# Closing steps of three passes moved beside the fourth pass, in a layer of recurrent attention and a ternary feed-forward block

## The edit

1. The last 16 pieces of w2 (48 to 63) are read twice: once among pieces 16 to 47, one for every two of these, for the sum of absolute values alone, and once in their place, for their signs alone. VectorE's sums are all taken before the third pass is evicted.
2. The round trip of the mean through HBM is issued behind the read of piece 49.
3. From piece 53 on the read queue takes the reads of two v behind each piece, and ScalarE two silus and two stores behind the signs of each piece from 54 on. v = 0 to 21 are so interleaved, with 4 buffers for the values and 2 each for s and x; v = 24 to 31 have buffers of their own for s and x.
4. Pieces 60 to 63 are multiplied tile by tile, where before each piece went over all tiles.

```diff
+    ORDER2 = []
+    for q in range(64):
+        ORDER2.append((q, True, q < 48))
+        if 16 <= q < 48 and q % 2:
+            ORDER2.append((48 + (q - 16) // 2, False, True))
+    SIGNS2 = [sum(s for _, s, _ in ORDER2[:i + 1]) for i in range(len(ORDER2))]
+    SUMS2 = [sum(a for _, _, a in ORDER2[:i + 1]) for i in range(len(ORDER2))]
+    PLACE2 = {q: i for i, (q, sign, _) in enumerate(ORDER2) if sign}
+    LAST_SUM = max(i for i in range(len(ORDER2)) if ORDER2[i][2])
+    def sums_upto(q):
+        return [i for i in range(PLACE2[q] + 1) if ORDER2[i][2]]
+    def f2_tile_end(db, t):
+        return 8 * (16 * db + 15) + t + 1 if db < 3 else 8 * 60 + 4 * (t + 1)
...
-        zb = [sb(f"zb{i}", (126 + 2 * i) * KB, 512, F32) for i in range(8)]
-        sin = [sb(f"sin{i}", (70 + 2 * i) * KB, 512, F32) for i in range(6)]
-        xin = [sb(f"xin{i}", (82 + 2 * i) * KB, 512, F32) for i in range(6)]
+        zb8 = [sb(f"zb{i}", (126 + 2 * i) * KB, 512, F32) for i in range(8)]
+        zb = zb8[:4]
+        sin = [sb(f"sin{i}", (134 + 2 * i) * KB, 512, F32) for i in range(2)]
+        xin = [sb(f"xin{i}", (138 + 2 * i) * KB, 512, F32) for i in range(2)]
+        sin8 = [sb(f"sin8_{i}", (70 + 2 * i) * KB, 512, F32) for i in range(8)]
+        xin8 = [sb(f"xin8_{i}", (86 + 2 * i) * KB, 512, F32) for i in range(4)]
...
+        def s_place(v):
+            return sin[v % 2] if v < 24 else sin8[v - 24]
+        def x_place(v):
+            return xin[v % 2] if v < 24 else xin8[v - 24] if v < 28 else (sin + xin)[v - 28]
+        def s_ready(v):
+            return (s_in[v % 2], 16 * (v // 2 + 1)) if v < 24 else (s8_in[v - 24], 16)
+        def x_ready(v):
+            return (xf_in[v % 2], 16 * (v // 2 + 1)) if v < 24 else (x8_in[v - 24], 16)
...
-            for q in range(64):
-                if q >= 3:
-                    e.wait_ge(sgn2, q - 2)
-                    e.wait_ge(abs2, q - 2)
-                e.dma_start(out=w2f[q % 3][:], in_=w2_hbm[q]).then_inc(w2_in[q % 3], 16)
-                if q == 8:
+            def final_loads(v):
+                db, t = v // 8, v % 8
+                if v == 0:
+                    for i in range(8):
+                        e.wait_ge(S2_out[i], 16 * 3)
+                if db < 3:
+                    if v >= 4:
+                        e.wait_ge(o_out[v % 4], 16 * (v // 4))
+                    e.dma_start(out=zb[v % 4][:], in_=S2_hbm[v]).then_inc(z_in[v % 4], 16)
+                    if v >= 2:
+                        e.wait_ge(ms_done, v - 1)
+                elif v == 24:
+                    e.wait_ge(sgn2, 64)
+                e.dma_start(out=s_place(v)[:], in_=s_hbm[v]).then_inc(s_ready(v)[0], 16)
+                if 2 <= v < 24:
+                    e.wait_ge(ax_done, v - 1)
+                if v == 28:
+                    e.wait_ge(ax_done, 24)
+                e.dma_start(out=x_place(v)[:],
+                            in_=x_hbm[TOWN + t * 128:TOWN + (t + 1) * 128, db * 512:(db + 1) * 512]
+                            ).then_inc(x_ready(v)[0], 16)
+            vs = list(range(24))
+            for i, (q, sign, summed) in enumerate(ORDER2):
+                if i >= 3:
+                    e.wait_ge(sgn2, SIGNS2[i - 3])
+                    e.wait_ge(abs2, SUMS2[i - 3])
+                e.dma_start(out=w2f[i % 3][:], in_=w2_hbm[q]).then_inc(w2_in[i % 3], 16)
+                if i == 8:
                     e.wait_ge(q2_done, 64)
+                    for j in range(3):
+                        e.wait_ge(s_out[j], 16 * (11, 11, 10)[j])
                     e.dma_start(out=b2B[:], in_=b2B_hbm).then_inc(b2_in, 16)
-
-            e.wait_ge(al2_v, 1)
-            e.dma_start(out=al2_hbm.rearrange("o p -> p o"), in_=alphas[:, 81:82]).then_inc(al2_out, 16)
-            e.wait_ge(al2_out, 16)
-            e.dma_start(out=al2B[:], in_=al2_hbm.broadcast_to([128, 128])).then_inc(al2_in, 16)
-            e.wait_ge(sgn2, 64)
-            e.wait_ge(abs2, 64)
-            for i in range(3):
-                e.wait_ge(s_out[i], 16 * (11, 11, 10)[i])
-            for i in range(8):
-                e.wait_ge(S2_out[i], 16 * 3)
-            for v in range(32):
-                db, t = v // 8, v % 8
-                b, b6 = v % 8, v % 6
-                if db < 3:
-                    if v >= 8:
-                        e.wait_ge(o_out[b], 16 * (v // 8))
-                    e.dma_start(out=zb[b][:], in_=S2_hbm[v]).then_inc(z_in[b], 16)
-                if v >= 6:
-                    e.wait_ge(ms_done, v - 5)
-                e.dma_start(out=sin[b6][:], in_=s_hbm[v]).then_inc(s_in[b6], 16)
-                if v >= 6:
-                    e.wait_ge(ax_done, v - 5)
-                e.dma_start(out=xin[b6][:], in_=x_hbm[TOWN + t * 128:TOWN + (t + 1) * 128, db * 512:(db + 1) * 512]
-                            ).then_inc(xf_in[b6], 16)
-            for b in range(8):
-                e.wait_ge(o_out[b], 16 * 4)
+                if i == LAST_SUM + 2:
+                    e.wait_ge(al2_v, 1)
+                    e.dma_start(out=al2_hbm.rearrange("o p -> p o"), in_=alphas[:, 81:82]).then_inc(al2_out, 16)
+                    e.wait_ge(al2_out, 16)
+                    e.dma_start(out=al2B[:], in_=al2_hbm.broadcast_to([128, 128])).then_inc(al2_in, 16)
+                if sign and q >= 53:
+                    for v in vs[2 * (q - 53):2 * (q - 53) + 2]:
+                        final_loads(v)
+            for v in range(22, 32):
+                final_loads(v)
+            for b in range(4):
+                e.wait_ge(o_out[b], 16 * 8)
...
+            def store_out(v):
+                e.wait_ge(ax_done, v + 1)
+                e.dma_start(out=out_hbm[(v % 8) * 128:(v % 8 + 1) * 128, (v // 8) * 512:(v // 8 + 1) * 512],
+                            in_=zb[v % 4][:]).then_inc(o_out[v % 4], 16)
+            def silu(v):
+                e.wait_ge(fz_done, v + 1)
+                e.activation(out=zb[v % 4][:], in_=zb[v % 4][:], func=AF.Silu).then_inc(si_done, 1)
             for db in range(4):
                 for q in range(16 * db + 5, min(64, 16 * db + 21)) if db else range(2, 21):
-                    e.wait_ge(w2_in[q % 3], 16 * (q // 3 + 1))
+                    i = PLACE2[q]
+                    e.wait_ge(w2_in[i % 3], 16 * (i // 3 + 1))
                     if q < 6:
                         e.wait_ge(q2_done, 64)
                     else:
                         e.wait_ge(f2_done, 8 * (q - 5))
-                    e.activation(out=sg2[q % 6][:], in_=w2f[q % 3][:], func=AF.Sign).then_inc(sgn2, 1)
+                    e.activation(out=sg2[q % 6][:], in_=w2f[i % 3][:], func=AF.Sign).then_inc(sgn2, 1)
+                    if q >= 54:
+                        for v in (2 * (q - 54), 2 * (q - 54) + 1):
+                            silu(v)
+                            if v >= 2:
+                                store_out(v - 2)
                 if db < 3:
                     for t in range(1, 8, 2):
                         v = 8 * db + t
-                        e.wait_ge(f2_done, 8 * (16 * db + 15) + t + 1)
+                        e.wait_ge(f2_done, f2_tile_end(db, t))
                         if v >= 8:
                             e.wait_ge(S2_out[v % 8], 16 * (v // 8))
                         else:
                             for i in range(2):
                                 e.wait_ge(s_out[i], 16 * 11)
-                        e.activation(out=zb[v % 8][:], in_=bank(t), func=AF.Copy).then_inc(ev2_act, 1)
-
-            def store_out(v):
-                e.wait_ge(ax_done, v + 1)
-                e.dma_start(out=out_hbm[(v % 8) * 128:(v % 8 + 1) * 128, (v // 8) * 512:(v // 8 + 1) * 512],
-                            in_=zb[v % 8][:]).then_inc(o_out[v % 8], 16)
-
-            for v in range(32):
-                e.wait_ge(fz_done, v + 1)
-                e.activation(out=zb[v % 8][:], in_=zb[v % 8][:], func=AF.Silu).then_inc(si_done, 1)
-                if v >= 3:
-                    store_out(v - 3)
-            for v in range(29, 32):
+                        e.activation(out=zb8[v % 8][:], in_=bank(t), func=AF.Copy).then_inc(ev2_act, 1)
+            for v in range(20, 32):
+                silu(v)
+                store_out(v - 2)
+            for v in range(30, 32):
                 store_out(v)
...
-            for db in range(4):
-                for q in range(16 * db + 5, min(64, 16 * db + 21)) if db else range(0, 21):
-                    e.wait_ge(w2_in[q % 3], 16 * (q // 3 + 1))
-                    e.reduce_sum(out=aw1[:, 64 + q:65 + q], in_=w2f[q % 3][:], axis=AX.X,
+            done = 0
+            for db in range(3):
+                for i in sums_upto(16 * db + 20)[done:]:
+                    q = ORDER2[i][0]
+                    e.wait_ge(w2_in[i % 3], 16 * (i // 3 + 1))
+                    e.reduce_sum(out=aw1[:, 64 + q:65 + q], in_=w2f[i % 3][:], axis=AX.X,
                                  apply_absolute_value=True).then_inc(abs2, 1)
-                if db < 3:
```

(92 more changed lines are left out.)

## The program it belongs to

```
xn = layernorm(x)
s  = recurrent_attention(xn)                      # untouched by the change; its result waits in HBM (ssc)
h  = gelu(bit_linear(xn, w1, b1))
g  = silu(bit_linear(h, w2, b2))                  # w2: 2048 x 8192
out = x + s * g

bit_linear(x, w, b) = quantised(rms_norm(x)) @ (sign(w) * mean(abs(w))).T + b
```

## Where the time went without the edit

| what | value |
|---|---|
| time, median of 3 (range) | 1752.94 us (1748.27 to 1756.89) |
| the profiled execution: its time, its span | 1747.95 us, 1746.4 us |
| TensorE, VectorE, ScalarE, GpSimd busy | 79%, 59%, 48%, 10% |
| one matmul of the second product (128x512) | 380 ns, 2048 of them |
| a piece's signs (ScalarE), its sum (VectorE) | 1909 ns, 2284 ns |
| one piece of w2, from issue to landing | 4.9 us |
| closing: scale and bias, silu, times s, plus x | 852, 630, 786, 1282 ns, 32 of each (24 of the first read S2sc, 8 of 742 ns read PSUM) |

### Profiler output for the unedited kernel

How to read it: one execution, slowest core, us unless ns; L and a number is a source line. 1 busy time by engine, 2 the same in 40 slices (tenths; PEclk the granted TensorE clock), 3 DMA queues, 4 the chain that set the end, 5 groups by cost and what they waited for, 6 DMA issues and landing times.

```text
span 1746.4 us, 18931 instructions; the slowest of 8 cores (1725.6 to 1746.4 us)
## 1 busy us (share of the span) xinstructions
PE 1372.1 (79%) x6466; PEld 618.6 (35%) x6466; DVE 1028.7 (59%) x870; ACT 833.7 (48%) x728; POOL 173.3 (10%) x156
## 2 busy tenths in 40 slices
PE   0676699999999999999958775123999999999900
PEld 0332344333333334444424333122444444444400
DVE  5954561799999995333244576989533324333334
ACT  5753452788888883222134566757323222232211
POOL 0010110122222221000000000000001000000224
PEclk9788899999999999999978887555999999999955
DMA  6633973444444446753477744234746446463698
GB/s 197 227 109 117 262 232 113 154 147 145 145 145 145 145 145 181 145 121 73 120 194 180 192 139 139 96 105 176 275 162 199 147 155 204 144 207 132 190 263 270
DMA packets 92206, 289.78 MB, mean 166 GB/s; under 512 B 9040, under 2 KB 17360, under 8 KB 73232
## 3 DMA queue, kind: packets, MB, share of 16 engines
q1 hardware_dynamic: 48576, 196.17, 34.7%
q0 software_dynamic: 15088, 41.95, 11.0%
q10 hardware_dynamic: 28448, 50.46, 7.9%
HBM read 250.00 MB, written 56.62 MB: 176 GB/s over the span
## 4 chain that ended last, share of the span: by engine, by line
PE 54%; DVE 15%; DMA 13%; issue 11%; ACT 4%; SPq 1%; ACTq 1%; POOL 0%; DVEq 0%; POOLq 0%
PE pm L931 23%; PE pm L776 14%; PE pm L859 6%; DMA row<-S1sc 5%; PE pm L902 4%; DVE d L632 3%; DVE d L624 3%; DVE row L708 2%; PE pm L846 2%; PE pm L824 2%; DMA zb<-S2sc 2%; DMA xt<-x_sh 2%; ACT k2T L438 2%; DMA out<-zb 2%; DMA sin<-ssc 2%
## 5 line engine op out<-in xcount | busy, mean ns | idle before, releaser
L776 PE MATMUL pm<-sl,k1T 128*128 128x512 bf16 x2048 | 477.1, 389 | 32.6 <-ACT k1T L353 25.8
L931 PE MATMUL pm<-sg,k2T 128*128 128x512 bf16 x2048 | 444.2, 380 | 1.4 <-ACT k2T L449 1.4
L776 PEld LDWEIGHTS pm<-sl,k1T 128*128 128x128 bf16 x2048 | 196.5, 100 | 313.2 <-issue 105.3
L931 PEld LDWEIGHTS pm<-sg,k2T 128*128 128x128 bf16 x2048 | 200.8, 98 | 244.6 <-issue 4.4
L721 DVE TENSOR_REDUCE aw<-w2f 128x1 f32<-128x2048 f32 x64 | 145.5, 2284 | 194.5 <-DMA w2f<-w2blk 194.5
L459 ACT ACTIVATE sg<-w2f 128x2048 bf16<-128x2048 f32 x62 | 118.4, 1909 | 270.1 <-PE pm L931 260.1
L917 PE MATMUL pm<-eyeb_t,k2c 128*128 128x128 bf16 x512 | 59.6, 308 | 142.8 <-DVE k2c L715 142.8
L492 DVE TENSOR_REDUCE aw<-w1f 128x1 f32<-128x2048 f32 x64 | 144.9, 2267 | 5.5 <-DMA w1f<-w1blk 5.4
L902 PE MATMUL pm<-WoB,yfB 128*128 128x512 bf16 x512 | 119.3, 397 | 23.0 <-ACT sev L413 16.2
L294 ACT ACTIVATE sl<-w1f 128x2048 bf16<-128x2048 f32 x64 | 120.9, 1898 | 5.3 <-DMA w1f<-w1blk 2.6
L632 DVE TENSOR_TENSOR_SCAN d<-a,d 128x1024 f32<-128x1024 f32 x32 | 113.1, 3535 | 0.0
(11 more groups left out here) (107 smaller groups left out, 1245.8 us busy)
## 6 DMA issues: line engine op xcount, KB each, us to landing
w1f<-w1blk SPq DMA_DIRECT2D x64, 1024.0 KB, 5.6
w2f<-w2blk SPq DMA_DIRECT2D x64, 1024.0 KB, 4.9
S1sc<-ev ACTq DMA_DIRECT2D x128, 256.0 KB, 2.5
row<-S1sc SPq DMA_DIRECT2D x32, 1024.0 KB, 7.5
xt<-x_sh POOLq DMA_DIRECT2D x16, 1024.0 KB, 7.0
WgB<-Wg POOLq DMA_DIRECT2D x16, 512.0 KB, 5.8
WoB<-Wo POOLq DMA_DIRECT2D x4, 2048.0 KB, 25.0
ssc<-sev ACTq DMA_DIRECT2D x32, 256.0 KB, 2.0
```

Of the source, the lines that this page charges most:

```text
L776: m = e.matmul(bank(n % 4), k1T[:, k * TOWN + t * 128:k * TOWN + (t + 1) * 128], sl[ib % 2][:, k * 512:(k + 1) * 512], start=(k == 0), sto ...
L931: m = e.matmul(bank(t), k2T[t][:, ic * 128:(ic + 1) * 128], sg2[q % 6][:, c * 512:(c + 1) * 512], start=(ic == 0), stop=(ic == 63))
```

## A guess before measuring

It took TensorE to bound the kernel until 1663 us, then 83 us of DMA-bound closing. Signs of 54 near 1598, nine steps to 1724, then 1.9 + 27.6 + 7 give 1760; it predicted 1767 us, range 1738 to 1793.

## On the chip

Change in run time: +4.0%.

| | before | after |
|---|---|---|
| time, median | 1749.56 us (5 runs) | 1821.42 us (5 runs) |
| ratio | | 1.0398, 95% interval 1.0368 to 1.0428 |
| profiled execution: time, span of the slowest core | 1747.95, 1746.4 us | 1821.42, 1819.9 us |
| end of the third pass (start of VectorE's last eviction), slowest core | 1552.09 us | 1558.39 us |
| from there to the end | 194.3 us | 261.5 us |

The account below looks back on a forecast made before the run.

Parts of the forecast that it names:

- a late start: Start of the fourth pass: pieces 50 to 52 lie behind the mean's write and broadcast, leaving some 30 us without matmuls.
- a slow pace of the fourth pass: Fourth pass with two v behind each piece: a step takes about 14 us where TensorE wants 6.9.
- A gap of about 30 us at the start of the fourth pass.: TensorE's second tile waits for ScalarE's eviction of the odd tiles, behind the signs of 52, until about 1584 us.
- A step of about 14 us: 5 us of engine work, then 2.6 MB at 265 GB/s, 10 us.: Fourth pass: the next piece's read waits for two v's adds and stores; nine steps from 1598 to near 1724 us.
- All last four pieces wait for the signs of 63: 1.9 + 27.6 us of matmuls + 7 us for the last v.: End of the kernel: signs of 63 near 1724 us, then signs, matmuls and the last v, giving 1760 us.
- The second reads of 16 MB cost nothing.: Passes two and three: the second reads fit, since a piece every 6.9 us leaves DMA half idle.
- Up to 75 us of closing come off the tail.: Tail of the kernel: the change takes up to 75 us of closing off it, paid for twice in the fourth pass.

## Review

### Why the prediction was wrong

The forecast was 1767 us, slower, with a range to 1793; measured were 1821 us. (Its own sum gives 1760; it gives no reason for the 7 us more.) Its direction held, and so did the two mechanisms that it named, a late start and a slow pace of the fourth pass, but three terms were too small: 207.5 us were forecast from the third pass's end to the end of the kernel, and the slowest core took 261.5. The step that failed most is the price of a round of the fourth pass, 14 us forecast and 17.0 measured.

**The main cause of the slowdown** is that, from piece 54 on, the read of the next piece of w2 stands in a ring of waits with the closing of two v, and the ring takes 17.0 us where TensorE needs 6.9. With the reads of v moved three pieces later in the queue, and nothing else, the kernel went from 4.0% to 1.0% slower than before (about 52 of 70 us), and the step from 17.0 to 12.6 us; some 11 us of this are the earlier start of the steps, in the mean of the eight cores. The second cause is the gap at the start of the fourth pass: with the mean's round trip three pieces later, alone, the kernel was 2.7% slower (about 23 us back, uncertain by some 8). With both edits it was 0.3% slower, level with the kernel before.

Point by point:

1. *A gap of about 30 us at the start of the fourth pass.* Right: TensorE stood 30.03 us for ScalarE's eviction of the odd tiles, which stood behind the signs of pieces 50 to 52, which stood behind the mean's trip. Inside the sum two errors cancel: the reads of these pieces went out at once behind the issue of the mean's broadcast, where the forecast let them wait 6.5 us for it, and the last of them took 14.9 us, where it had about 10 for all three. On the other cores the gap was 22 to 35 us. From the pass's end to the signs of piece 54 45 us were forecast and 53.0 came: +8. The eviction and its stores ran late, and the read of piece 54 took 9.0 us with the first reads of v ahead of it.
2. *A step of about 14 us: 5 us of engine work, then 2.6 MB at 265 GB/s, 10 us.* This is the step that failed most: +27 us in nine. The engine work was priced without the transfers that stand in it: from one piece's signs to the issue of the next piece's read 9.8 us pass, not 5. And it took the reads of a step to follow one another at full rate. They don't: the next piece's read is issued behind a store (2.9 us), a read of S2sc that waits for it (3.2), a scaling, a multiply and an add (3.5 with their hand-overs), and then takes 6.6 us itself. DMA was 0.59 to 0.63 busy at 188 GB/s, so bytes were not what it waited for. One link that the forecast left out is VectorE's order, in which the multiply of the odd v stands behind the scaling of the next v, and so behind a store. Turning that order round didn't shorten the step (17.4 us), since the odd v's scaling and its store then came later; that link alone is not the cause, the ring is longer.
3. *All last four pieces wait for the signs of 63: 1.9 + 27.6 us of matmuls + 7 us for the last v.* Wrong by +19, and in kind. From the signs of 63 to the end 55.2 us passed. TensorE was off the chain: with the last pieces multiplied piece by piece its work ended 19 us earlier behind those signs and the end stayed 55.3 us behind them. At the signs of 63 the silus of fourteen v (18 to 31) and all that follows them were still to come, at 3.9 us each (55.2 / 14), and the forecast priced only one. The 11.56 MB that move in these 55 us take 42 to 46 us even at the 254 to 273 GB/s of the closing before (an estimate), so the forecast's 36.5 was too little by its own rate. Four buffers more for the last v took 1 to 3 us off this part, so the reuse of buffers wasn't the main thing. What the rest is stays open.
4. *The second reads of 16 MB cost nothing.* Right: TensorE was busy without a gap through the three passes, with DMA 0.58 busy against 0.49, and they took 333.8 us against 333.0 on the slowest core.
5. *Up to 75 us of closing come off the tail.* The tail behind the last matmul did shrink, from 83 us to 24. But the matmuls ended 126 us later, counted from the third pass's end (111.2 us before, 237.5 after). Even with both edits that cure the waits, 51 us off the tail (83 to 32) stand against 59 us more until the last matmul (111.2 to 170.4), since the closing's reads and stores then share DMA with the pieces and a step takes 11.5 us.

That last line says where the hoped-for gain went. Behind the third pass the kernel before moved 42.24 MB in 193.5 us, 218 GB/s in the mean:

```profile
DMA packets 19396, 42.24 MB, mean 218 GB/s; under 512 B 2350, under 2 KB 2478, under 8 KB 18348
```

At the 254 to 273 GB/s of its own closing these bytes take 155 to 166 us. So 27 to 39 us of idle DMA were there to win (an estimate from these rows), not the 83 of the tail; a chain that leaves DMA 0.6 busy spends more than that. And the change moves more behind the third pass than the kernel before. Before, the reads of the pieces up to 55 had been issued by then; in the change the read queue waits for the mean's trip with piece 49, so that six pieces more are left (the views of before from 1552.9 us, then of the change from 1559 us):

```profile
w2f<-w2blk SPq DMA_DIRECT2D x8, 1024.0 KB, 4.9
```

```profile
DMA packets 20153, 48.15 MB, mean 185 GB/s; under 512 B 2416, under 2 KB 2544, under 8 KB 18352
w2f<-w2blk SPq DMA_DIRECT2D x14, 1024.0 KB, 7.3
```

48.15 MB take 176 to 190 us at the same rates. That leaves 4 to 17 us to win against 193.5 even with no wait at all (an estimate), and 18 to 30 us with both edits, which move 44.61 MB there.

The Trainium skill (DMA: Bandwidth & Descriptors, section "Issuing engines are not separate DMA queues") says that DMAs started by different engines run on the same 16 DMA engines and interleave. The traces agree: in the nine steps ScalarE's stores of 256 KB landed after 2.3 to 3.5 us in the change (median 2.6), where the read queue was waiting for them, and after 3.1 to 9.0 us (median 5.5) with the reads of v moved later, when reads ran beside them. Those long stores and the bytes, 3.0 MB a step or 11 to 12 us at 254 to 273 GB/s, are two reasons why the step with the reads moved stops at 12 us and doesn't go to 6.9; which of them holds it wasn't tried.

### What to carry to other kernels

Before work is moved beside another stage, follow one round of the new order through every engine's program and every queue, and price it as a ring: each wait in it by the landing time of its transfer alone, not by bytes over rate. A prefetch that stands in one in-order queue behind reads that wait for results (stores, adds) is no prefetch; put it two or three places ahead of them. And count the bytes behind the point where the two kernels part: bytes over the rate already reached estimates the most that an overlap can give, whatever the length of the tail. Count them for the new order too: what it reads ahead less than the old one has to move behind that point.

### What the runs showed of the hardware

- The write of 128 values of 4 bytes to HBM kept the queue that waited for it for 11.7 us on the change's slowest core, with DMA 0.01 busy, and for 7.0 to 9.4 us on the other seven. With the trip issued later, beside the eight stores of 256 KB of the eviction, it took 8.5 to 10.0 us on four cores and 19.4 to 21.6 us on four. A store of 256 KB took 2.3 to 3.5 us in the change's nine steps. The Trainium skill (DMA: Bandwidth & Descriptors, section "Anatomy of one DMA — SWDGE (gpsimd) path") puts the fixed cost of a DMA at about 2.0 us for GpSimd's; this transfer, started by SyncE, took several times that on every core.
- TensorE's clock fell when it was starved: granted 0.57 in the stretch from 1700 to 1750 us, where it was busy 9.36 of 50 us, and 1.00 in the passes without gaps. The 32 matmuls of a piece after a wait took 8.8 to 9.4 us against 6.9. No matmul stood in the chain of waits of the nine steps, and with TensorE done 19 us earlier at the end the end did not move.
